# GAT layers: the last round of groups written out in the order in which its stages can follow the landing of their rows

## The chip, the cores and the metric

The kernel runs on one core of one Trainium2 chip. The metric is the device time of the whole program in microseconds. A core has five engines that run their own instruction streams in program order and wait for each other by semaphores: PE (TensorE, matrix products), DVE (VectorE), ACT (ScalarE), POOL (GpSimd) and SP (SyncE).

## The reference

The program is a stack of graph networks over 3125 nodes with 128 features and 100000 edges sorted by receiver. A GIN layer, an equivariant layer and an attention layer come first. The last part, which the change touches, is three GAT layers. Each computes, for its own weights:

```
h = x @ W;  al_s = h @ a_src;  al_d = h @ a_dst;  al_e = ea @ We @ a_edge
alpha = leaky_relu(al_s[src] + al_d[dst] + al_e, 0.2)
amax  = segment_max(alpha, dst);  ex = exp(alpha - amax[dst])
coef  = ex / (segment_sum(ex, dst) + 1e-16)
out   = segment_sum(h[src] * coef, dst) + bias        (then a norm, leaky_relu, the next layer)
```

Self loops are included; the kernel adds them in the node phase.

## The kernel before, in words

The edges are laid out in 832 tiles of 128 slots, sorted by receiver block (25 blocks of 125 nodes). Two tiles form a pair that belongs to one block, two pairs form a group, so a GAT layer has 208 groups of four tiles. `gat_messages` (L1936) handles one layer. For each tile POOL gathers 128 rows of the table h (with al_s in a further column) by an indirect DMA (`gathers`, L588), four to a group.

A running maximum and a running sum go from pair to pair. For group k the stages are these.

- ACT `index_stage` (L596): the row numbers of the senders as integers, for POOL.
- DVE `match` (L2082): a matrix `other` that tells for each slot and each node of the block whether the slot's receiver is another node. It doesn't need the rows.
- PE `turn` (L2033) transposes `other`; ACT `turn_over` (L1989) makes the one-hot `turned` from it.
- DVE `sources` (L2090) is the stage that waits for the gathered rows: al_s plus the edge logit, written twice.
- DVE `mask` (L2097), PE `turn_masked` (L2040), DVE `find` (L2105): the maximum for each node of the block.
- DVE `add_al_d` (L2110), `rectify_found` (L2116), `run_top` (L2121): the running maximum after the pair, in `node_terms`; `drops` (L2128) gives by how much it rose, ACT `scales` (L1996) the factor for the older sum.
- PE `spread_terms` (L2047): al_d and the maximum for each slot.
- DVE `edge_sums` (L2138), `edge_alphas` (L2143), `shifts` (L2148), ACT `exponentials` (L2001), DVE `weigh` (L2153): the weights, spread into a matrix.
- PE `sum_tiles` (L2058, by `sum_pairs`, L650): weights times rows. DVE `add_first` (L2160) and `add_second` (L2171) add the two pairs to the running sum.
- ACT `store` (L2006): the running sum and maximum into the block's place.

The order on each engine is written out by hand through `in_steps` (L111). It gets a list of stages with a lag. Step n runs each stage, in the order of the list, for group n - lag. With a ring of 8 (DEEP), steps 0 to 7 are straight code, steps 8 to 207 are 25 passes of a loop with 8 steps each (`Fori`, L128; the groups' numbers are register values there), and steps 208 to 215 drain the lags in straight code (L137). On DVE the lags run from 0 (`match`) over 1 (`sources`, `mask`) and 2 (`find` to `drops`), 3 (`edge_sums` to `shifts`) and 4 (`weigh`) to 5 (`add_first`, `add_second`), so that a stage mostly finds its input ready. PE has `turn` at 0, `turn_masked` at 1, `sum_tiles` at 4, `spread_terms` at 2. ACT has the index at 0, `turn_over` at 3, `store` at 8, `exponentials` at 6, `scales` at 5. POOL has the gathers alone.

Semaphores count groups from a credit of 8, so that `made(k)` means that group k's output is there and `free(k, ring)` that the buffer's last user is done. Buffers: rows and `other` 8 deep, `turned`, `source`, `run` and `scale` 4, `masked`, `weighted`, `top`, `alpha`, `weight`, `drop` and the sums' bank 2, the banks of the two transposes 1. After a layer's last group every engine meets at a barrier (L166), and the node phase begins (`Merge.dve`, L2205, for DVE's first operation).

Of the kernel before, what the change touches and what calls it, by code (L numbers as in the profile page):

```python
# [46 lines left out]
GROUPS = -(-MOST_PAIRS // GROUP_PAIRS)  # L47
# [12 lines left out]
def ds(start, size):  # L60
    return bass.ds(start.at if isinstance(start, Turn) else start, size)
# [14 lines left out]
RING = 4  # L76
DEEP = 8
# [4 lines left out]
def made(k):  # L82

    return k + (CREDIT + 1)


def free(k, ring=RING):

    return k + (CREDIT + 1 - ring)
# [18 lines left out]
    return isinstance(used, int) and used == 0  # L108


def in_steps(engine, count, stages, ring=RING):  # L111

    lead = -(-max(max(lag for lag, _ in stages), ring) // ring) * ring

    def step(n):
        for lag, stage in stages:
            if 0 <= n - lag < count:
                stage(n - lag, (n - lag) % ring, (n - lag) // ring)  # L120

    for n in range(lead):
        step(n)

    first, last = CREDIT + 1 - ring - max(lag for lag, _ in stages), CREDIT + ring
    registers = {c: engine.alloc_register(f"count{next(REGISTERS)}")
                 for c in range(max(first, CREDIT + 1 - lead), last + 1)}
    with engine.Fori(lead // ring, count // ring) as i:  # L128
        for c, register in registers.items():
            engine.reg_mov(register, i * ring + c)  # L130
        for turn in range(ring):
            for lag, stage in stages:
                q = turn - lag
                stage(Turn(i, ring, q, registers), q % ring, i + q // ring)
    for register in registers.values():
        engine.free_register(register)
    for n in range(count // ring * ring, count + lead):  # L137
        step(n)


def in_turns(engine, low, high, stage, ring):
# [454 lines left out]
def index_stage(act, m, index, source, gathered, ready):  # L596

    def stage(k, s, used):
        if not is_new(used):

            act.wait_ge(gathered[s], used * (16 * GROUP))
            act.nop(nofuse=True)
        act.copy(index[:, s, :], source[:, ds(k * GROUP, GROUP)]).then_inc(ready, 1)
    return stage
# [1331 lines left out]
def gat_messages(nc, m, table):  # L1936
# [4 lines left out]
    with Phase(nc, f"gat{m.layer}") as ph:  # L1941
# [42 lines left out]
        @block.scalar  # L1984
        def _(act):
            for s in (index_ready, turned_ready, scale_ready, exp_ready, first_stored, stored):
                act.sem_inc(s, CREDIT)

            def turn_over(k, s, used):  # L1989
                s = s % RING  # L1990
                act.wait_ge(other_turned, made(k))
                act.wait_ge(terms_spread, free(k))
                act.activation(turned[:, s, :, :], turned_bank[0:LANES, :, :], ACT.Copy, bias=1.0, scale=-1.0)\  # L1993
                    .then_inc(turned_ready, 1)

            def scales(k, s, used):  # L1996
                act.wait_ge(drop_ready, made(k))
                act.wait_ge(added, free(k))
                act.activation(scale[:, s % RING, :], drop[:, s % 2, :], ACT.Exp).then_inc(scale_ready, 1)

            def exponentials(k, s, used):  # L2001
                act.wait_ge(shift_ready, made(k))
                act.wait_ge(weighted_ready, free(k, 1))
                act.activation(weight_bank[:, 0:GROUP], weight[:, s % 2, :], ACT.Exp).then_inc(exp_ready, 1)

            def store(k, s, used):  # L2006
                for p in range(GROUP_PAIRS):
                    b = act.value_load(m.receiver_block[0:1, ds(k * GROUP_PAIRS + p, 1)], min_val=0,
                                       max_val=BLOCKS - 1)
                    if p == 0:  # L2010
                        act.wait_ge(added, made(k))
                        act.nop(nofuse=True)

                    act.wait_ge(*((stored, free(k, 1)) if p == 0 else (first_stored, made(k))))
                    act.nop(nofuse=True)
                    act.copy(m.acc[:, ds(b, 1), 0:D + 1], run[:, s % RING, p, :])  # L2016
                    act.copy(m.top[:, ds(b, 1)], m.node_terms[:, ds(k * GROUP_PAIRS + (p + 1), 1), 0])\
                        .then_inc(first_stored if p == 0 else stored, 1)

            in_steps(act, GROUPS, [(0, index_stage(act, m, index, m.sender, gathered, index_ready)),  # L2020
                                   (3, turn_over), (8, store), (6, exponentials), (5, scales)], DEEP)

        @block.gpsimd
        def _(pool):
# [3 lines left out]
        @block.tensor  # L2028
        def _(pe):
            for s in (other_turned, masked_turned, terms_spread, summed):  # L2030
                pe.sem_inc(s, CREDIT)

            def turn(k, s, used):  # L2033
                pe.wait_ge(other_ready, made(k))
                pe.wait_ge(turned_ready, free(k, 1))
                for j in range(GROUP):
                    last = pe.transpose(turned_bank[0:LANES, j, :], other[:, s, j, :], m.ident[:, :])  # L2037
                last.then_inc(other_turned, 1)

            def turn_masked(k, s, used):  # L2040
                pe.wait_ge(masked_ready, made(k))
                pe.wait_ge(found, free(k, 1))
                for j in range(GROUP):
                    last = pe.transpose(masked_bank[0:LANES, j, :], masked[:, s % 2, j, :], m.ident[:, :])  # L2044
                last.then_inc(masked_turned, 1)

            def spread_terms(k, s, used):  # L2047
                pe.wait_ge(top_ready, made(k))
                pe.wait_ge(turned_ready, made(k))
                pe.wait_ge(shift_ready, free(k, 2))  # L2050
                pe.nop(nofuse=True)
                for j in range(GROUP):
                    last = pe.matmul(spread(s % 2)[:, j, :], turned[:, s % RING, j, :],  # L2053
                                     m.node_terms[:, ds(k * GROUP_PAIRS + (1 + j // PAIR), 1), :], start=True,
                                     stop=True)
                last.then_inc(terms_spread, 1)

            def sum_tiles(k, s, used):  # L2058
                pe.wait_ge(weighted_ready, made(k))
                pe.wait_ge(added, free(k, 2))  # L2060
                sum_pairs(pe, lambda j: weighted[:, s % 2, j, :], lambda j: rows[:, s, j, 0:D + 1], sums_of_pair, s)\
                    .then_inc(summed, 1)

            in_steps(pe, GROUPS, [(0, turn), (1, turn_masked), (4, sum_tiles), (2, spread_terms)], DEEP)

        @block.vector
        def _(dve):
# [103 lines left out]
            def add_second(k, s, used):  # L2171
# [5 lines left out]
            in_steps(dve, GROUPS, [  # L2177
                (1, sources), (2, find), (0, match), (2, add_al_d), (3, edge_sums), (1, mask), (2, rectify_found),
                (3, edge_alphas), (4, weigh), (2, run_top), (3, shifts), (5, add_first), (2, drops),
                (5, add_second)], DEEP)  # L2180


class Merge:
# [330 lines left out]
```

## Time and profile before

| what | value |
|---|---|
| median of 3 runs | 7780.38 us (7778.92 to 7783.39) |
| the profiled execution, whole time | 7781.67 us |
| its span, first to last instruction | 7780.0 us |
| granted TensorE clock, mean over the span | 0.777 |
| busy: PE / DVE / ACT / POOL | 5323.1 / 5422.5 / 2236.5 / 5517.1 us |
| gathers of the three GAT layers (L591) | 2496, mean 944 ns |

Times in the rows are microseconds from the span's start, unless marked ns. PEld is TensorE's weight load, which stands ahead of its matmuls and overlaps them. "Granted clock" 1.0 is 2.4 GHz, 0.5 is 1.2 GHz. A timeline row gives start, duration, engine, line, operation, output and inputs, the number of merged instructions, and in brackets how long the engine had been idle and what released it ("issue" is nothing that the profile shows).

### The profile page before, as it was taken

What the parts mean: (1) busy time and instruction counts of PE and PEld (TensorE: products, weight loads), DVE (VectorE), ACT (ScalarE), POOL (GpSimd) and SP (SyncE); (2) the same over time, 40 slices, a digit from 0 to 9 for tenths busy, and PEclk for the clock granted to TensorE, in tenths of its full rate; (3) what the DMA queues carried; (4) which work ended last, traced back from release to release, by engine and by line L of the source; (5) the groups of instructions that cost most, each with busy time, mean ns of one, the idle gap of its engine ahead of it and who ended that gap; (6) DMA issues with size and microseconds to landing.
All of it is one profiled execution on the core that took longest, in us unless ns stands there. A gap on an engine that the chain in (4) does not pass through costs nothing. (4 is left out here: it accounts for less than half of the span.)

```text
span 7780.0 us, 155319 instructions
## 1 busy us (share of the span) xinstructions
PE 5323.1 (68%) x27545; PEld 4214.2 (54%) x27546; DVE 5422.5 (70%) x17374; ACT 2236.5 (29%) x9078; POOL 5517.1 (71%) x5788
## 2 busy tenths in 40 slices
PE   0399714444478888866666477777688888677776
PEld 0155313333344444555555477776578777576775
DVE  9999822222278888766666677777677777677776
ACT  1288600000021111222222233333333333333333
POOL 5777777777657777567777477777477776577774
PEclk9999855555578888789999778888677777688887
DMA  1000021111111111133333222222122222122221
GB/s 75 6 7 7 7 76 53 53 53 53 47 48 51 51 51 51 43 99 105 105 105 105 69 55 55 55 55 55 45 54 54 54 54 50 49 55 55 55 55 42
DMA packets 210121, 430.19 MB, mean 55 GB/s; under 512 B 96110, under 2 KB 112073, under 8 KB 208766
## 3 DMA queue, kind: packets, MB, share of 16 engines
q0 software_dynamic: 198080, 392.29, 18.9%
q1 hardware_dynamic: 11560, 31.55, 1.1%
q14 instruction: 315, 2.58, 0.1%
q10 hardware_dynamic: 144, 3.41, 0.1%
q8 instruction: 22, 0.36, 0.0%
HBM read 402.34 MB, written 24.53 MB: 55 GB/s over the span
## 5 line engine op out<-in xcount | busy, mean ns | idle before, releaser
L591 POOL DMA_INDIRECT gat_rows<-gat_table,gat_index x2496 | 2355.3, 944 | 968.4 <-issue 693.6
L591 POOL DMA_INDIRECT attention_rows<-attention_table,attention_index x832 | 786.2, 945 | 344.9 <-issue 253.0
L591 POOL DMA_INDIRECT equivariant_rows<-equivariant_table,equivariant_index x832 | 809.2, 973 | 307.7 <-issue 246.6
L591 POOL DMA_INDIRECT gin_rows<-in_x,gin_index x832 | 794.3, 955 | 267.5 <-issue 252.3
L395 POOL DMA_INDIRECT edges_by_receiver<-record,index x781 | 762.5, 976 | 285.6 <-issue 237.2
L653 PE MATMUL gat_sums<-gat_rows,gat_weighted 128*125 128x129 f32 x4992 | 944.2, 349 | 22.2 <-DVE gat_weighted L2156 11.2
L653 PE MATMUL gin_sums<-gin_rows,gin_onehot 128*125 128x128 f32 x1664 | 424.4, 434 | 758.9 <-DMA gin_rows<-in_x,gin_index 740.2
L2037 PE MATMUL gat_turned_bank<-ident,gat_other 128*125 128x128 f32 x2496 | 534.1, 346 | 593.1 <-DVE gat_other L2085 591.1
L653 PEld LDWEIGHTS gat_sums<-gat_rows,gat_weighted 128*125 128x125 f32 x4992 | 845.7, 254 | 97.2 <-DVE gat_weighted L2156 92.9
L653 PEld LDWEIGHTS gin_sums<-gin_rows,gin_onehot 128*125 128x125 f32 x1664 | 363.9, 322 | 819.3 <-DMA gin_rows<-in_x,gin_index 800.7
L2053 PEld LDWEIGHTS gat_terms_bank<-node_terms,gat_turned 125*128 125x128 f32 x4992 | 756.8, 231 | 0.0
L2037 PEld LDWEIGHTS gat_turned_bank<-ident,gat_other 128*125 128x125 f32 x2496 | 400.5, 229 | 634.8 <-DVE gat_other L2085 632.6
L2053 PE MATMUL gat_terms_bank<-node_terms,gat_turned 125*128 (+1 forms) x4992 | 718.3, 266 | 0.0
L2016 ACT COPY acc<-gat_run 125x129 f32 x1248 | 375.1, 301 | 1138.0 <-DVE gat_run L2173 810.5
L564 PE MATMUL order_spread<-tile_hot,slot_hot 128*128 128x416 f16 x3128 | 574.4, 339 | 120.9 <-ACT slot_hot L438 118.4
L1993 ACT ACTIVATE gat_turned<-gat_turned_bank 125x512 f32<-125x512 f32 x624 | 372.3, 597 | 914.0 <-PE gat_turned_bank L2037 905.3
L644 DVE TENSOR_TENSOR acc<-acc,gin_sums 125x128 f32 x416 | 119.4, 287 | 735.8 <-PE gin_sums L653 695.0
L2044 PE MATMUL gat_masked_bank<-ident,gat_masked 128*125 128x128 f32 x2496 | 544.9, 353 | 57.0 <-DVE gat_masked L2101 50.3
L653 PE MATMUL equivariant_sums<-equivariant_message,equivariant_onehot 128*125 128x256 f32 x1664 | 553.0, 490 | 2.3 <-DVE acc L644 2.3
L564 PEld LDWEIGHTS order_spread<-tile_hot,slot_hot 128*128 128x128 f16 x3128 | 294.6, 97 | 400.4 <-DVE tile_hot L539 142.8
L2044 PEld LDWEIGHTS gat_masked_bank<-ident,gat_masked 128*125 128x125 f32 x2496 | 417.9, 238 | 161.6 <-DVE gat_masked L2101 159.4
L653 PEld LDWEIGHTS equivariant_sums<-equivariant_message,equivariant_onehot 128*125 128x125 f32 x1664 | 373.8, 235 | 242.8 <-issue 176.3
(387 smaller groups left out, 10566.7 us busy)
## 6 DMA issues: line engine op xcount, KB each, us to landing
gat_rows<-gat_table,gat_index POOLq DMA_INDIRECT x2496
gin_rows<-in_x,gin_index POOLq DMA_INDIRECT x832, 2.5
equivariant_rows<-equivariant_table,equivariant_index POOLq DMA_INDIRECT x832, 2.5
attention_rows<-attention_table,attention_index POOLq DMA_INDIRECT x832
edges_by_receiver<-record,index POOLq DMA_INDIRECT x782, 2.1
records<-edges_by_receiver SPq DMA_DIRECT2D x1, 6400.0 KB, 19.2
gat_table<-h SPq DMA_DIRECT2D x12, 383.8 KB
edges_by_receiver<-records SPq DMA_DIRECT2D x1, 3328.0 KB, 20.9
```

Of the source, the lines that this page charges most:

```text
L395: pool.indirect_dma_start(out=table[:, :], out_offset=bass.IndirectOffsetOnAxis(ap=index[:, k % FILL_RING, c:c + 1], axis=0), in_=record[: ...
L564: last = pe.matmul(spread[:, v, h, 0:half], slot_hot[:, s, v, :], tile_hot[:, s, h * half:(h + 1) * half], start=first, stop=final)
L591: pool.indirect_dma_start(out=rows[:, j, :], out_offset=None, in_=table, in_offset=bass.IndirectOffsetOnAxis(ap=index[:, j:j + 1], axis=0))\
L644: dve.tensor_tensor(sums, sums, sums_of_pair(s % 2, p), ALU.add)\
L653: last = pe.matmul(sums_of_pair(s % 2, j // PAIR), left(j), right(j), start=j % PAIR == 0, stop=j % PAIR == PAIR - 1)
L1993: act.activation(turned[:, s, :, :], turned_bank[0:LANES, :, :], ACT.Copy, bias=1.0, scale=-1.0)\
L2016: act.copy(m.acc[:, ds(b, 1), 0:D + 1], run[:, s % RING, p, :])
L2037: last = pe.transpose(turned_bank[0:LANES, j, :], other[:, s, j, :], m.ident[:, :])
L2044: last = pe.transpose(masked_bank[0:LANES, j, :], masked[:, s % 2, j, :], m.ident[:, :])
L2053: last = pe.matmul(spread(s % 2)[:, j, :], turned[:, s % RING, j, :], m.node_terms[:, ds(k * GROUP_PAIRS + (1 + j // PAIR), 1), :], start= ...
```

## The change

`in_steps` gets a parameter `arrivals`, one time for each stage. When it is given, the loop makes 24 passes instead of 25. All stage calls that are then left (on DVE 147, on PE 39, on ACT 52) are written out as straight code with constant group numbers, sorted by 5.0 us times the group number plus the stage's arrival. The three engines' lists in `gat_messages` get such times; `sources`, which waits for the rows, is the zero. Stages, waits and buffers are the same as before, and so are POOL's program and all other users of `in_steps`.

```diff
+GATHER_TIME = 5.0
-def in_steps(engine, count, stages, ring=RING):
+def in_steps(engine, count, stages, ring=RING, arrivals=None):
...
-    with engine.Fori(lead // ring, count // ring) as i:
+    rounds = count // ring - (arrivals is not None)
+    with engine.Fori(lead // ring, rounds) as i:
...
-    for n in range(count // ring * ring, count + lead):
-        step(n)
+    if arrivals is None:
+        for n in range(rounds * ring, count + lead):
+            step(n)
+        return
+    left = [(k * GATHER_TIME + arrival, i, k) for i, ((lag, _), arrival) in enumerate(zip(stages, arrivals))
+            for k in range(rounds * ring - lag, count)]
+    for _, i, k in sorted(left):
+        stages[i][1](k, k % ring, k // ring)
...
             in_steps(act, GROUPS, [(0, index_stage(act, m, index, m.sender, gathered, index_ready)),
-                                   (3, turn_over), (8, store), (6, exponentials), (5, scales)], DEEP)
+                                   (3, turn_over), (8, store), (6, exponentials), (5, scales)], DEEP,
+                     (-25.0, -14.0, 14.0, 5.4, 4.4))
...
-            in_steps(pe, GROUPS, [(0, turn), (1, turn_masked), (4, sum_tiles), (2, spread_terms)], DEEP)
+            in_steps(pe, GROUPS, [(0, turn), (1, turn_masked), (4, sum_tiles), (2, spread_terms)], DEEP,
+                     (-15.0, 1.2, 6.7, 4.0))
...
             in_steps(dve, GROUPS, [
                 (1, sources), (2, find), (0, match), (2, add_al_d), (3, edge_sums), (1, mask), (2, rectify_found),
                 (3, edge_alphas), (4, weigh), (2, run_top), (3, shifts), (5, add_first), (2, drops),
-                (5, add_second)], DEEP)
+                (5, add_second)], DEEP,
+                     (0.0, 2.2, -16.0, 3.0, 4.6, 0.4, 3.3, 4.9, 5.9, 3.6, 5.2, 7.8, 3.85, 8.3))
```

## Rows read from the trace of the kernel before

**Rows 1.** Stretches: us, busy time of PE, PEld, DVE, ACT, POOL, PEclk, DMA share, GB/s.

```profile
5559.20:6598.90 1039.70, 885.87 (x4935) 818.72 (x4935) 808.93 (x3295) 347.20 (x1632) 784.91 (x832) 0.74 0.22 54
5493.40:5514.60 21.20, 13.86 (x61) 13.00 (x60) 10.03 (x38) 4.98 (x29) 0.00 (x0) 0.50 0.00 0
```

**Rows 2.** Timeline, layer 3: one DVE step that nothing holds.

```profile
7702.03 0.15 DVE L2094 TENSOR_TENSOR gat_source<-gat_rows,edge_logit 128x4 f32<-128x4 f32 x1
...
7704.94 1.15 PE L653 MATMUL gat_sums<-gat_rows,gat_weighted 128*125 128x129 f32 x8
...
7705.53 0.34 DVE L2173 SCALAR_TENSOR_TENSOR gat_run<-gat_run,gat_scale,gat_sums 125x129 f32<-125x129 f32 x1
7705.79 0.16 DVE L2094 TENSOR_TENSOR gat_source<-gat_rows,edge_logit 128x4 f32<-128x4 f32 x1
```

**Rows 3.** Timeline, end of layer 1.

```profile
5490.86 0.94 POOL L591 DMA_INDIRECT gat_rows<-gat_table,gat_index  x1 [0.30 <-issue]
...
5493.44 0.16 DVE L2094 TENSOR_TENSOR gat_source<-gat_rows,edge_logit 128x4 f32<-128x4 f32 x1 [0.70 <-DMA gat_rows<-gat_table,gat_index]
...
5495.37 0.68 DVE L2101 SCALAR_TENSOR_TENSOR gat_masked<-gat_other,gat_own 128x500 f32<-128x500 f32 x1
...
5496.10 0.92 PEld L2044 LDWEIGHTS gat_masked_bank<-ident,gat_masked 128*125 128x125 f32 x4 [1.11 <-DVE gat_masked L2101]
...
5496.90 1.84 PEld L653 LDWEIGHTS gat_sums<-gat_rows,gat_weighted 128*125 128x125 f32 x8
...
5503.47 1.83 PEld L2053 LDWEIGHTS gat_terms_bank<-node_terms,gat_turned 125*128 125x128 f32 x8
...
5505.50 0.16 DVE L2140 TENSOR_TENSOR gat_alpha<-gat_source,gat_terms_bank 128x4 f32<-128x4 f32 x1 [2.76 <-PE gat_terms_bank L2053]
5505.77 0.16 DVE L2145 SCALAR_TENSOR_TENSOR gat_alpha<-gat_alpha 128x4 f32<-128x4 f32 x1
...
5508.72 0.17 ACT L2004 ACTIVATE gat_weight_bank<-gat_weight 128x4 f32<-128x4 f32 x1
...
5509.79 1.78 PEld L653 LDWEIGHTS gat_sums<-gat_rows,gat_weighted 128*125 128x125 f32 x8 [1.33 <-DVE gat_weighted L2156]
5509.79 2.08 PE L653 MATMUL gat_sums<-gat_rows,gat_weighted 128*125 128x129 f32 x8 [1.03 <-DVE gat_weighted L2156]
...
5512.12 0.35 DVE L2167 SCALAR_TENSOR_TENSOR gat_run<-gat_run,gat_scale,gat_sums 125x129 f32<-125x129 f32 x1 [1.67 <-PE gat_sums L653]
5512.57 0.35 DVE L2173 SCALAR_TENSOR_TENSOR gat_run<-gat_run,gat_scale,gat_sums 125x129 f32<-125x129 f32 x1
5513.14 0.30 ACT L2016 COPY acc<-gat_run 125x129 f32 x1 [1.29 <-DVE gat_run L2173]
...
5514.62 0.19 DVE L2205 TENSOR_TENSOR gat_nodes_peak<-own,top 125x25 f32<-125x25 f32 x1 [1.70 <-PEq L166]
```

**Rows 4.** Timeline, end of layer 2.

```profile
6598.92 0.16 DVE L2094 TENSOR_TENSOR gat_source<-gat_rows,edge_logit 128x4 f32<-128x4 f32 x1 [1.01 <-DMA gat_rows<-gat_table,gat_index]
...
6619.86 0.19 DVE L2205 TENSOR_TENSOR gat_nodes_peak<-own,top 125x25 f32<-125x25 f32 x1 [1.70 <-PEq L166]
```

**Rows 5.** Timeline, end of layer 3: last gather and node phase.

```profile
7701.95 0.95 POOL L591 DMA_INDIRECT gat_rows<-gat_table,gat_index  x1 [0.30 <-issue]
...
7723.86 0.19 DVE L2205 TENSOR_TENSOR gat_nodes_peak<-own,top 125x25 f32<-125x25 f32 x1 [1.69 <-PEq L166]
```

**Rows 6.** Timeline, start of layer 1: running maximum and spread.

```profile
4467.41 0.22 DVE L2123 TENSOR_TENSOR_SCAN node_terms<-reset,node_terms,gat_top 125x2 f32<-125x2 f32 x1 [0.48 <-DVE gat_top L2118]
...
4467.91 1.82 PEld L2053 LDWEIGHTS gat_terms_bank<-node_terms,gat_turned 125*128 125x128 f32 x8
```

**Rows 7.** Timeline, end of layer 3: spread at full clock.

```profile
7709.50 0.97 PEld L2053 LDWEIGHTS gat_terms_bank<-node_terms,gat_turned 125*128 125x128 f32 x8
...
7710.67 0.16 DVE L2140 TENSOR_TENSOR gat_alpha<-gat_source,gat_terms_bank 128x4 f32<-128x4 f32 x1 [0.25 <-PE gat_terms_bank L2053]
```

**Rows 8.** Timeline, layer 3: the head of the loop's last pass.

```profile
7672.43 0.16 DVE L2094 TENSOR_TENSOR gat_source<-gat_rows,edge_logit 128x4 f32<-128x4 f32 x1 [5.26 <-issue]
```

## The prediction

> **What bounds the kernel now.** I read the granted clock and the busy time by stretch first, then the timeline at the end of each GAT layer, then what each operation there waits for. In a layer the gathers set the pace: 832 of them in 1039.7 us, 1.25 us each, 5.0 us for a group of four [rows 1]. PE and DVE have room in that: a whole DVE step takes 3.76 us when nothing holds it (7702.03 to 7705.79) [rows 2]. So no order of the stages inside a layer changes its pace unless the engines fall behind 5.0 us. What the change can reach is the end: from the landing of the last group's rows to the first DVE operation of the node phase. Layer 1: rows at 5493.44, node phase at 5514.62, 21.2 us [rows 3]. Layer 2: 6598.92 to 6619.86, 20.9 us [rows 4]. Layer 3: its last gather starts at 7701.95 [rows 5]; in layer 1 the rows were there 2.58 us after that start (5490.86 to 5493.44) [rows 3], so they land at about 7704.5, and the phase begins at 7723.86, 19.4 us. Together 61.5 us.
>
> **What the change does.** It executes nothing more or less. DVE, PE and ACT leave the loop one round earlier; what is left (on DVE 147 stages, groups 195 to 207) is written out by 5.0 k + arrival. POOL's order is untouched, no DMA is moved. Sorting the arrivals gives the DVE cycle for group k: sources(k), shifts(k-1), mask(k), weigh(k-1), find(k), add_first(k-1), add_al_d(k), rectify(k), add_second(k-1), run_top(k), drops(k), match(k+4), edge_sums(k), edge_alphas(k), then sources(k+1). PE: turn(k+3), turn_masked(k), sum_tiles(k-1), spread_terms(k). Before, edge_sums(k) stood two steps behind sources(k). Now it stands ahead of sources(k+1). The engines execute in order, so one group's whole latency must fit into one period.
>
> **The price of one cycle at half clock (1.2 GHz)**, starts counted from sources(k). source_again follows 0.08 later, and a dependent small operation comes 0.27 after its source (5505.50 to 5505.77): mask 0.35. The masked transposes follow 0.73 later (5495.37 to 5496.10): 1.08. sum_tiles(k-1) goes onto PE 0.80 behind them (5496.10 to 5496.90): 1.88. add_first(k-1) waits for it, 2.33 (5509.79 to 5512.12): 4.21 [rows 3]. find(k) (estimate: starts at 2.4, is over by 3.1) lies beside that. But add_al_d(k) is queued behind add_first(k-1): 0.26 later, 4.47 (the spacing 7705.53 to 7705.79 [rows 2]). rectify 4.74, add_second 4.81 (estimate 0.07 behind), run_top 5.07. From run_top to the weight load of spread_terms 0.50 (4467.41 to 4467.91) [rows 6]: 5.57. edge_sums 2.03 later (5503.47 to 5505.50) [rows 3]: 7.60, edge_alphas 7.87, sources(k+1) 7.99. Drops and match hide under the spread; the two copies of store hide on ACT.
>
> **At full clock (2.4 GHz)** two terms shrink. The sums take 1.15 instead of 2.08 on PE [rows 2, 3], so 2.33 becomes 1.40, and the spread's 2.03 becomes 1.17 (7709.50 to 7710.67) [rows 7]. The cycle is 7.99 - 0.93 - 0.86 = 6.2 us (6.1 with the shorter transposes; I take 6.13). Against a landing every 5.0, DVE loses 1.13 us a group at full clock and 2.99 at half. Without the wait of add_first the full-clock cycle would be about 5.2, still no catching up.
>
> **The entry.** In the old order, when sources(199) is due, only groups up to 194 are added, 3.76 us after sources(198). The new list puts ahead of sources(199): add_first(195), weigh(196) with its sums, add_first(196), edge_sums to weigh(197) with its sums, add_first(197), then rectify, run_top, spread and edge_sums of 198. At full clock, from sources(198): sums(195) begin at 2.91 (7702.03 to 7704.94) [rows 2], add_first(195) 4.31, add_second 4.76 (0.45 later, 5512.12 to 5512.57 [rows 3]), match(200) 5.02, weigh(196) 5.70 (0.68 long), sums(196) 6.5 behind turn(200), add_first 7.9, add_second 8.35, match(201) 8.6, edge_sums(197) 9.3, alphas 9.55, shifts 9.8. The exponential comes 0.37 later (0.15 long plus 0.22, the gap between 5512.57+0.35 and ACT's 5513.14), the sums 1.07 after that (5508.72 to 5509.79): 11.25. add_first(197) 12.65, run_top(198) 13.5, spread 14.0, edge_sums 15.2, sources(199) 15.6. Its rows are there at 5.0, so DVE enters 10.6 us late. At half clock three sums (0.93 each), the spread (0.86) and slower transposes make that 14.3. Nothing recovers it: the cycle is longer than 5.0.
>
> **The tail.** From sources(207): edge_alphas 7.87 at half clock, shifts 8.14, exponential 8.51, sums 9.58, add_first 11.91, add_second 12.36, next phase 2.05 later (5512.57 to 5514.62) [rows 3]: 14.4. At full clock 11.6.
>
> **The sum.** From landing of group 207 to the node phase: all at full clock 10.6 + 8 x 1.13 + 11.6 = 31.2 us a layer, three layers 93.7, less 61.5: +32. All at half clock 14.3 + 8 x 2.99 + 14.4 = 52.6, three layers 158, less 61.5: +96. A loss even at the cheap end. For the clock: layer 2, where DVE waits for rows, was granted 0.74 on average (half the time at the lower level), and the drain of layer 1, with a wait between sums and sums, 0.50 throughout [rows 1]. The new cycle has such waits in every group, so I take three quarters of the groups at half clock (cycle 7.5), an entry midway (12.4) and a tail at half (14.4): 12.4 + 8 x 2.5 + 14.4 = 46.8 a layer, 140.5 in all, +79. The profiled execution took 7781.67 (span 7780.0), 1.3 above the median of 7780.38; 7781.67 + 79 - 1.3 = 7859 us.
> The Trainium skill (TensorE: Matmul & The Clock Gate, section "HAM oscillation — how this bites in real kernels") says that waits between bursts of matmuls send PE back to its throttled rate. By that rule alone the sum would be the +96 end. The row of the drain agrees (0.50), that of layer 2 only partly.
>
> **Side costs at nothing.** POOL: gather(k) wants sum_tiles(k-8). Group 207's first gather starts 33 us after rows 199 landed, sums(199) come some 23 us after, 10 us of cover. index(207) stands on ACT behind scales(201); with DVE 17 us late there it comes at +22 and is wanted at +23, so cover is thin; a stall would only delay rows that DVE isn't ready for. The loop's jump back: DVE once stood 5.26 us with nothing to wait for at a loop head (7672.43) [rows 8]. One of 25 such jumps a layer goes. Only in layer 3 was it still felt, 1.3 us at the last group (7705.79 against 7704.5) [rows 2].
> The Trainium skill (Runtime: NRT & Kernel Launch, section "Instruction fetch mechanics") holds that a taken branch breaks the sequential prefetch of code and that this speaks for unrolling. The row agrees with the stall. By this rule the change would gain 1.3 us in the sum above instead of nothing.
>
> **Rivals.**
> (A) Faster: the list keeps pace with the landings and the backlog at the entry costs nothing. Mechanism: only group 207's own latency follows its landing, 11.6 to 14.4 us instead of 20.5; three layers win 19 to 27. Time 7758. For: the arrival times step by 5.0, the measured pace, and DVE has 1.2 us to spare per group. Against: the waits of the cycle above, each of which has its row. It decides the other way once a cycle is longer than 5.0.
> (B) No change: entry late by 10.6 but a cycle of 5.0 or less at full clock (if add_first doesn't hold find's successors): 10.6 + 11.6 = 22.2 a layer, +5. Time 7786.
> (C) Slower, but the clock stays full: +32, 7813. For: with DVE late there is no wait for rows, which was the wait in layer 2. Against: PE's work of a 3.76 us step is spread over 6.1 us, with two waits inside.
> (D) Half clock throughout, or POOL held as well: +96 or more, 7877 and up.
>
> **Chances.** Forecast (7825 to 7870) 0.50, C 0.18, D 0.13, B 0.09, A 0.10. A measurement tells about 0.2% (15.6 us) from no change: faster 0.10, same 0.09, slower 0.81. The range runs from B's 7785 to 7890, a little over D; A and the ends beyond are left out. The likeliest case's own range is 7825 to 7870.
>
> **What would show it.** In the profile after: sources(199) some 10 to 14 us behind its rows in each layer; the spacing of sources from group 199 on 6 to 8 us instead of 5.0; DVE idle before add_first released by PE's sums, and before edge_sums released by spread_terms; 40 us or more from the last rows to the node phase; POOL's pace unchanged at 1.25. I am wrong if sources(207) starts within 2 us of its landing, or if the spacing is 5.0 or less: then A or B holds. Spacings of 6.1 with PE granted 1.0 would be C.

## The result and the profile after

The changed kernel takes 7868.51 us (median of 5 runs, 7861.97 to 7873.09); the kernel before, on the same chip, 7781.66 (5 runs, 7778.92 to 7786.03). Ratio 1.011, 95% interval 1.0096 to 1.0123: slower, by 87 us. The forecast was 7859 with a range of its own of 7825 to 7870. The span grew by 84.2 us (7780.0 to 7864.2). In this section and the next, a line number of DVE is 12 or 13 higher than in the kernel before, one of PE or POOL 10 or 11.

**One cycle.** The timeline of the kernel after, layer 1, from sources(199) to sources(200), DVE and PE.

```profile
5467.56 0.16 DVE L2106 TENSOR_TENSOR gat_source<-gat_rows,edge_logit 128x4 f32<-128x4 f32 x1
...
5467.98 0.68 DVE L2113 SCALAR_TENSOR_TENSOR gat_masked<-gat_other,gat_own 128x500 f32<-128x500 f32 x1
...
5468.71 0.92 PEld L2055 LDWEIGHTS gat_masked_bank<-ident,gat_masked 128*125 128x125 f32 x4 [0.88 <-DVE gat_masked L2113]
...
5469.51 1.84 PEld L663 LDWEIGHTS gat_sums<-gat_rows,gat_weighted 128*125 128x125 f32 x8
...
5470.04 0.69 DVE L2119 TENSOR_REDUCE gat_top<-gat_masked_bank 125x2 f32<-125x512 f32 x1 [0.79 <-PE gat_masked_bank L2055]
5471.90 0.35 DVE L2179 SCALAR_TENSOR_TENSOR gat_run<-gat_run,gat_scale,gat_sums 125x129 f32<-125x129 f32 x1 [1.18 <-PE gat_sums L663]
5472.17 0.15 DVE L2124 TENSOR_TENSOR gat_top<-gat_top,node_terms 125x2 f32<-125x2 f32 x1
...
5472.81 0.22 DVE L2135 TENSOR_TENSOR_SCAN node_terms<-reset,node_terms,gat_top 125x2 f32<-125x2 f32 x1
5473.14 1.78 PEld L2064 LDWEIGHTS gat_terms_bank<-node_terms,gat_turned 125*128 125x128 f32 x8 [1.79 <-issue]
5473.17 1.83 PE L2064 MATMUL gat_terms_bank<-node_terms,gat_turned 125*128 125x2 f32 x8 [1.52 <-DVE node_terms L2135]
...
5475.12 0.16 DVE L2152 TENSOR_TENSOR gat_alpha<-gat_source,gat_terms_bank 128x4 f32<-128x4 f32 x1 [0.97 <-PE gat_terms_bank L2064]
5475.39 0.16 DVE L2157 SCALAR_TENSOR_TENSOR gat_alpha<-gat_alpha 128x4 f32<-128x4 f32 x1
5475.49 0.16 DVE L2106 TENSOR_TENSOR gat_source<-gat_rows,edge_logit 128x4 f32<-128x4 f32 x1
```

Read the brackets: DVE stands three times in one cycle, for the masked transposes (0.79), for the sums (1.18) and for the spread (0.97). Each time it waits for something that it fed only two or three stages earlier (mask for find, weigh for add_first, run_top for edge_sums), and each time sources(200), whose rows have long landed, is queued behind. Note the second wait: add_al_d(199) (L2124) needs only find, but starts 0.27 after add_first(198). The cycle is 7.93 us; the rows come every 5.0.

**The waits.** The view of waits of DVE, last group of sources in the loop to the node phase of layer 1; columns: waiting, released by, us in total, times, longest. First the kernel after (5451 to 5544), then the kernel before (5451 to 5515).

```profile
DVE gat_run L2179 <- PE gat_sums L663: 15.6, 12, 2.4
...
DVE gat_alpha L2152 <- PE gat_terms_bank L2064: 9.6, 10, 1.6
...
DVE gat_top L2119 <- PE gat_masked_bank L2055: 7.1, 9, 0.8
```

```profile
DVE gat_alpha L2140 <- PE gat_terms_bank L2053: 6.4, 5, 2.8
DVE gat_source L2094 <- issue: 5.0, 1, 5.0
...
DVE gat_run L2167 <- PE gat_sums L653: 1.7, 1, 1.7
```

Waits for PE take 32.3 us after, in a stretch of 93 us, against 8.1 before, in 64 us.

**The three ends.** Timeline of the kernel after: sources(198) and (207) and the node phase of layer 1 (sources(199) stands above), then sources(207) and the node phase of layers 2 and 3, with the last gather of each layer on POOL [rows 3 to 5].

```profile
5451.01 0.16 DVE L2106 TENSOR_TENSOR gat_source<-gat_rows,edge_logit 128x4 f32<-128x4 f32 x1 [0.27 <-DMA gat_rows<-gat_table,gat_index]
...
5490.01 0.94 POOL L601 DMA_INDIRECT gat_rows<-gat_table,gat_index  x1 [0.75 <-ACT gat_index L613]
...
5493.75 0.94 POOL L601 DMA_INDIRECT gat_rows<-gat_table,gat_index  x1 [0.30 <-issue]
...
5529.91 0.16 DVE L2106 TENSOR_TENSOR gat_source<-gat_rows,edge_logit 128x4 f32<-128x4 f32 x1
...
5543.32 0.19 DVE L2218 TENSOR_TENSOR gat_nodes_peak<-own,top 125x25 f32<-125x25 f32 x1 [1.70 <-PEq L176]
...
6626.41 0.94 POOL L601 DMA_INDIRECT gat_rows<-gat_table,gat_index  x1 [0.30 <-issue]
...
6660.75 0.16 DVE L2106 TENSOR_TENSOR gat_source<-gat_rows,edge_logit 128x4 f32<-128x4 f32 x1
...
6675.32 0.19 DVE L2218 TENSOR_TENSOR gat_nodes_peak<-own,top 125x25 f32<-125x25 f32 x1 [1.70 <-PEq L176]
...
7758.46 0.94 POOL L601 DMA_INDIRECT gat_rows<-gat_table,gat_index  x1 [0.30 <-issue]
...
7793.93 0.16 DVE L2106 TENSOR_TENSOR gat_source<-gat_rows,edge_logit 128x4 f32<-128x4 f32 x1
...
7808.14 0.19 DVE L2218 TENSOR_TENSOR gat_nodes_peak<-own,top 125x25 f32<-125x25 f32 x1 [1.70 <-PEq L176]
```

With rows there 2.58 us after the last gather starts [rows 3], the ends are 5496.33, 6628.99 and 7761.04, and the node phase follows 47.0, 46.3 and 47.1 later: 140.4 us against 61.5 before. The index of group 207 also held POOL a little (0.75 us idle where 0.30 is usual; in layers 2 and 3 1.31 and 1.37), 2.5 us in all, by which these ends come later: 78.9 + 2.5 = 81.4. Another 2.5 us were there before the first GAT gather (4453.47 before, 4455.93 after), where both kernels are the same. In the 14 traces of this document, whose code is the same up to there, that first gather comes anywhere from 4448.0 to 4457.5, so 2.5 us is within the scatter between executions and no effect of the change. That makes 83.9 of 84.2.

**The clock.** Stretches of the kernel after, columns as in [rows 1]: layer 1, the last rows to the node phase, and three of its cycles.

```profile
5496.30:5543.30 47.00, 28.45 (x122) 25.86 (x122) 22.40 (x83) 8.76 (x41) 0.00 (x0) 0.54 0.00 1
5505.90:5529.90 24.00, 14.91 (x63) 13.54 (x62) 11.81 (x46) 4.09 (x19) 0.00 (x0) 0.50 0.00 0
```

PE runs at 1.2 GHz in nearly all of it. From the last rows to the node phase, layers 2 and 3 were granted 0.55 and 0.56.

### The profile page after: what moved, and what is told of

It is laid out like the page before. It is cut to its first block and busy times, and to the rows that moved or that the text cites. A ratio compares the mean times of both kernels' runs of the same rounds, so it can differ in the third digit from the quotient of the medians.

```text
span 7864.2 us, 154980 instructions
## 1 busy us (share of the span) xinstructions
PE 5300.0 (67%) x27545; PEld 4202.1 (53%) x27546; DVE 5440.8 (69%) x17374; ACT 2238.9 (28%) x9078; POOL 5516.8 (70%) x5788
## 5 line engine op out<-in xcount | busy, mean ns | idle before, releaser
L2055 PE MATMUL gat_masked_bank<-ident,gat_masked 128*125 128x128 f32 x2496 | 544.0, 353 | 87.6 <-DVE gat_masked L2113 81.4
L549 DVE TENSOR_SCALAR tile_hot<-order_ramp_bank,tile 128x832 f16<-128x832 f16 x782 | 506.5, 648 | 1.4 <-PE order_spread L574 1.4
```

Of the source, the lines that this page charges most:

```text
L549: dve.tensor_scalar(tile_hot[:, s, :], tile_ramp, tile[:, ds(c, 1)], None, ALU.is_equal)\
```

## The experiments

Theory T: an engine executes its list in order; sorting by arrival puts each consumer right behind its producer, so one group's whole latency becomes the period, and what decides is which stage stands behind which wait. Rivals: the straight code itself (its size, its fetching), the throttled PE whatever the order, or POOL.

The second column has, in brackets, the median of the kernel before, which ran beside each of them; it differs by up to 4.2 us from one group of runs to the next, so the ratio is what to compare.

| run | us (kernel before, beside it) | ratio to before, 95% interval | forecast |
|---|---|---|---|
| straight, old order | 7777.95 (7779.07) | 0.9997 [0.9988, 1.0007] | 7775 to 7785 |
| sorted, drain only | 7797.75 (7779.07) | 1.0024 [1.0015, 1.0034] | 7797 |
| sorted, two rounds | 7933.16 (7779.07) | 1.0197 [1.0181, 1.0213] | 7933 |
| adds later | 7822.3 (7779.07) | 1.0056 [1.004, 1.0071] | 7834 |
| edges later | 7832.45 (7776.89) | 1.0073 [1.0057, 1.0088] | 7790 to 7815 |
| + turn_over later | 7854.51 (7781.08) | 1.0095 [1.0079, 1.011] | 7812 to 7822 |
| + turn, store later | 7821.63 (7779.42) | 1.0052 [1.0037, 1.0068] | 7795 to 7805 |
| drain by 3.0 | 7790.51 (7776.89) | 1.0016 [1.0007, 1.0025] | 7772 to 7785 |
| drain by 2.0 | 7772.41 (7776.89) | 0.9995 [0.9986, 1.0004] | 7768 to 7775 |
| + store later | 7775.93 (7781.08) | 0.9992 [0.9983, 1.0001] | 7770 to 7772 |
| drain packed | 7769.73 (7781.08) | 0.9986 [0.9977, 0.9995] | 7762 to 7769 |
| rows first | 7768.39 (7779.42) | 0.9987 [0.9978, 0.9996] | 7764 to 7768 |

### Is it the straight code, or its order?

```diff
-    left = [(k * GATHER_TIME + arrival, i, k) for ...
+    left = [(k + lag, i, k) for ...
```

> The last round is straight code as in the changed kernel, but its stages stand in the old step order. Theory (order: DVE, which executes in order, must fit one group's whole latency into one period, 7.7 us against rows every 5.0): with the old order nothing is lost, 7775 to 7785 us, sources of groups 199 to 207 spaced 5.0 us or less after they have caught up, 18 to 21 us from the last rows to the node phase. Rival fetch (straight code costs instruction fetches): 7868 us or close to it, with idle time released by nothing in the profile. Rival clock (PE runs slower, whatever the order): granted clock in the last 40 us as in the changed kernel and a time near 7868.

Measured 0.9997: the last round in straight code in its old order (147 stage calls on DVE, 39 on PE and 62 on ACT) costs nothing that can be told, so all of the 87 us is the order. The Trainium skill (Runtime: NRT & Kernel Launch, section "Instruction fetch mechanics") speaks for unrolling; one loop jump less a layer gave nothing measurable here, though [rows 8] show such a stall of 5.26 us. The trace shows why: the spacing of sources(198) and (199) fell from 9.8, 5.3 and 9.1 us in the three layers to 4.9, 5.7 and 5.1, but before, DVE had caught up to within 1.3 us by group 207 anyway, and the three ends take 60.9 us together against 61.5.

### How many groups?

```diff
-    rounds = count // ring - (arrivals is not None)
+    rounds = count // ring                                # drain only
+    rounds = count // ring - 2 * (arrivals is not None)   # two rounds
```

> The loop keeps its 25 passes; only the stages of the drain (groups 203 to 207 on DVE) are sorted by the arrival times. Theory: the entry into the new order is paid once (about 11.8 us late at sources(207), as measured at sources(199) in the changed kernel), the eight cycles that lose 2.7 us each are not, and the tail is the same 14.2 us: 26.0 us from the last rows to the node phase against 20.5, three layers +16 us, 7797 us. Rival entry (the whole loss arises once where the orders change): as slow as the changed kernel, 7868 us. Rival fetch (the extra straight round costs it): no loss, 7780 us.

> Two rounds instead of one are taken out of the loop and sorted: 16 groups in the new order before the last. Theory: eight more cycles, each 7.7 us where rows come every 5.0, so +21.6 us a layer, +65 us on the changed kernel, 7933 us; POOL is held by late row numbers more often, which costs nothing more because DVE is later still. Rival entry: 7868 us as before. Rival fetch: the loss doubles, 7955 us.

Both came out within 1 us. With the drain alone sorted, sources(207) starts 12.0, 12.3 and 12.7 us after its rows, and the ends take 26.2 to 26.9 us a layer. From the changed kernel, eight more groups a layer cost 64.7 us (7933.2 less 7868.5), 2.69 us each: the cycle of 7.7 less 5.0. In the trace of two rounds the spacing of sources is mostly 7.93 and otherwise 7.1 to 8.3 us and doesn't shrink with time: nothing recovers. What stops growing is the lateness, at 30 to 35 us from group 198 on, because POOL is now held as well, mostly some 3.2 us ahead of a group where 0.30 is usual: DVE is so late that POOL falls back to its pace.

### One wait less

add_first and add_second behind run_top of the next group (arrivals 8.7 and 8.75 instead of 7.8 and 8.3).

> The changed kernel with one pair of arrivals altered on DVE: add_first 8.7 and add_second 8.75 instead of 7.8 and 8.3, so that run_top(k) no longer stands behind add_first(k-1), which waits for PE's sums. Theory: at half clock add_al_d then starts 3.27 us after sources instead of 4.60 (find ends there), the spread begins when PE's sums are done, and the cycle falls from 7.93 to about 6.5; eight cycles and the entry win 11 us a layer: 7834 us. Rival fetch: 7868 us unchanged. Rival clock: unchanged too, since PE's work and its waits stay.

The kernel with the adds later, timeline in layer 1.

```profile
5478.17 0.69 DVE L2119 TENSOR_REDUCE gat_top<-gat_masked_bank 125x2 f32<-125x512 f32 x1 [0.79 <-PE gat_masked_bank L2055]
5478.96 0.16 DVE L2124 TENSOR_TENSOR gat_top<-gat_top,node_terms 125x2 f32<-125x2 f32 x1
...
5480.04 0.35 DVE L2179 SCALAR_TENSOR_TENSOR gat_run<-gat_run,gat_scale,gat_sums 125x129 f32<-125x129 f32 x1 [0.26 <-PE gat_sums L663]
...
5481.87 0.16 DVE L2152 TENSOR_TENSOR gat_alpha<-gat_source,gat_terms_bank 128x4 f32<-128x4 f32 x1 [0.17 <-PE gat_terms_bank L2064]
```

Two stages moved behind run_top, and in this cycle two of the three waits are nearly gone (1.18 to 0.26, 0.97 to 0.17); over the end of layer 1 DVE's waits for PE fall from 32.3 to 16.0 us. The cycle falls from 7.7 to 6.4 us on average (6.0 to 6.9). That undoes half of the loss (from 86.9 to 43.2 us behind the kernel before), more than forecast. In each layer the eight cycles and the entry give 11.9 us, 11 forecast; the tail gives 1.2 that the forecast had left out, and POOL is no longer held (2.5 us in all).

The clock can't have given all of it. Stretches from sources(199) to sources(207) in layer 3, columns as in [rows 1], first the kernel after, then the one with the adds later:

```profile
7732.17:7793.93 61.76, 40.54 (x183) 36.39 (x182) 34.23 (x127) 12.90 (x57) 19.80 (x21) 0.58 0.10 25
7699.31:7751.76 52.45, 44.32 (x184) 39.87 (x183) 35.41 (x126) 13.06 (x57) 21.78 (x24) 0.51 0.12 32
```

The clock granted to the faster one is lower (0.51 against 0.58), and its cycles still take 6.2 to 6.9 us where 7.93 is usual at 1.2 GHz. In layers 1 and 2 it was granted 0.60 and 0.63 against 0.55 and 0.58. It is the plainest evidence for T: same work, same straight code, same groups.

### One period more between stages

edge_sums to the adds later by a period or most of one, so that no stage waits for what the one ahead of it has fed (the arrivals moved by 4.1 to 5.9; `scales` stayed at 4.4):

```diff
-  DVE (0.0, 2.2, -16.0, 3.0, 4.6, 0.4, 3.3, 4.9, 5.9, 3.6, 5.2, 7.8, 3.85, 8.3)
+  DVE (0.0, 2.2, -16.0, 3.0, 8.9, 0.4, 3.3, 9.1, 10.6, 3.6, 9.3, 13.7, 3.85, 13.95)
-  PE (-15.0, 1.2, 6.7, 4.0)      ACT (-25.0, -14.0, 14.0, 5.4, 4.4)
+  PE (-15.0, 1.2, 11.3, 4.0)     ACT (-25.0, -14.0, 19.0, 9.8, 4.4)
```

> The changed kernel with one more period of 5.0 us between a group's spread and its edge_sums: the arrivals of edge_sums, edge_alphas, shifts, weigh and both adds (and on ACT and PE of exponentials, scales and sum_tiles) are 4.2 to 5.7 us later, so that DVE never waits on the spread that it has just fed, nor on the sums that it has just fed. Theory (the time went because one group's whole latency had to fit in one period): the cycle should fall from 7.7 us to between 5.3 (full clock) and 6.2 us (half clock), the lateness at the entry from 11.8 to some 5 us, and the tail grow from 14.1 to some 15.3: 24 to 30 us from the last rows to the node phase in each layer, 7790 to 7815 in all, so most of the loss of the changed kernel goes and a small one is left. Rival (the loss comes from the throttled TensorE or from the straight code itself, whatever the order): the cycle stays above 7 us and the time above 7840. Of the run with only the adds later (7822) this differs in the edge_sums: if the waits before edge_sums were already harmless there, both times are the same.

A miss: 7832. The cycle was as forecast, 5.3 to 6.3, but sources(199) came 15.2, 15.0 and 15.2 us after its rows in the three layers where I had 5.3 (the 13.9 of the next expectation counts back from the last rows, which POOL, held once more, brought 1.3 us late). DVE's and ACT's timeline at the entry shows where:

```profile
5448.43 0.60 ACT L2003 ACTIVATE gat_turned<-gat_turned_bank 125x512 f32<-125x512 f32 x1 [4.95 <-PE gat_turned_bank L2048]
...
5450.36 0.15 ACT L2014 ACTIVATE gat_weight_bank<-gat_weight 128x4 f32<-128x4 f32 x1
...
5450.69 0.67 DVE L2168 SCALAR_TENSOR_TENSOR gat_weighted<-gat_other,gat_weight_bank 128x500 f32<-128x500 f32 x1 [2.24 <-ACT gat_weight_bank L2014]
...
5458.53 0.68 DVE L2168 SCALAR_TENSOR_TENSOR gat_weighted<-gat_other,gat_weight_bank 128x500 f32<-128x500 f32 x1 [3.40 <-ACT gat_weight_bank L2014]
```

The exponential stands on ACT behind turn_over of a later group than it did in the loop, and that one waits for PE; between the two stands a store as well (5449.17 to 5450.35). Two runs followed it, on ACT first (turn_over at -9.9, store at 20.0), then with store at 20.5 and turn at -13.7 on PE.

> As the run with the edge_sums one period later, but ScalarE's list is changed: turn_over at -9.9 instead of -14.0 and store at 20.0 instead of 19.0. In that run the entry, not the cycle, was the cost: sources(199) started 13.9 us after its rows where I had put 5.3, and DVE stood 2.2 and 3.4 us before weigh, released by the exponentials; on ScalarE those had just run behind turn_over of a later group, which had waited 4.95 and 5.45 us for TensorE, and behind store. Theory: the exponential of a group is held on ScalarE by the turn_over sorted ahead of it. Then the two waits go, the entry falls from 13.9 to 8 to 10 us, the cycle stays at 5.6 to 6.2: 7812 to 7822. Rival: the wait only moves (turn_over late holds the transposes on TensorE and then the match or spread): no change, 7828 to 7836.

> As the run with turn_over at -9.9, with two lists brought in line with it: store at 20.5 (behind turn_over, not ahead of it) and on TensorE the transposes of a later group's indicators (turn) at -13.7 instead of -15.0, behind the masked transposes of the group at hand. In the run before, the entry had fallen from 13.9 to 5.3 us, but in every cycle turn stood on TensorE for turn_over (20.2 us in 7 times), the masked transposes queued behind it, and find waited 20.8 us in 9 times: cycle 8.1 us. Theory (each engine's list is in order, so what is queued behind a late wait is late too; with these moves only real dependences are left): entry about 5.3, cycle 5.4 to 6.2, tail about 15.4: 25 to 28 us from last rows to node phase, 7795 to 7805 in all. That is still behind the kernel before, as its cycle can't go under 5.0. Rival: with one more period between the stages another wait takes the place (cycle 7 or more): 7825 or more.

The first is a miss: the theory held for the entry, the rival's mechanism for the rest, and worse than it said. The entry of layer 1 fell to 5.4 us (rows at about 5454.4, sources(199) at 5459.79), but the cycle rose to 8.0 to 8.7 (six of the eight of layer 1), as turn now stood on PE for turn_over. The view of waits of this kernel, 5440 to 5560:

```profile
DVE gat_top L2119 <- PE gat_masked_bank L2055: 20.8, 9, 3.2
PE gat_turned_bank L2048 <- ACT gat_turned L2003: 20.2, 7, 3.7
```

The second brought the best of the three, 7821.6, yet not the 7800 forecast: turn now stands on PE for 1.1 us between the masked transposes (5475.37) and the sums (5477.24), which add_first waits for, DVE still stands 0.79 us for the masked transposes, and the cycle is 6.5 to 7.0 in six of the eight of layer 1 (the trace is of an execution of 7832.7 us, the slowest of the four). What each of these is worth was not separated. Whether a sorted list with a cycle of 5.0 exists stays open; none of the five tried over the last round reached it. The old order, with lags of whole steps, has it [rows 2].

### A better drain

Where the loop keeps its 25 passes, only groups 203 to 207 are in flight, and the rows of all but one are there: the gathers' 5.0 is the wrong spacing to sort by. DVE and PE sorted with 3.0 k or 2.0 k:

```diff
+def in_steps(engine, count, stages, ring=RING, arrivals=None, pace=5.0):
+    rounds = count // ring
+    left = [(k * pace + arrival, i, k) for ...
```

> The loop keeps its 25 passes as in the kernel before. Only what it leaves (the drain: groups 203 to 207 in flight) is sorted, and on DVE and PE by 2.0 k + arrival instead of 5.0 k + arrival, because at this point four of the five groups' rows are already there: the spacing that the sort should assume is the engines', not the gathers'. Now sources, find, run_top of group 207 stand ahead of most work of groups 204 to 206. Theory (what matters is that no stage stands directly behind the wait of its own group): 17 to 18 us from the last rows to the node phase instead of 20.5, three layers save 5 to 11 us: 7768 to 7775, ratio 0.9985 to 0.9995. Rival (any sorted drain makes the waits of one group stand in a row, as the drain sorted by 5.0 did with 7797.75): 7785 or more. Rival (the drain is bound by its last group's latency alone): no change, 7776 to 7782.

> As the run before it, sorted by 3.0 k + arrival on DVE and PE: sources(207) comes behind weigh(205) and the second add of 204, so it starts some 2 to 4 us later than its rows, but fewer groups are in flight between. Theory: the time lies between those of 2.0 and 5.0, near the kernel before: 7772 to 7785. If the spacing assumed in the sort does nothing as long as it isn't 5.0, both equal each other.

Against the kernel before beside them, the drains sorted by 5.0 and 3.0 take 18.7 and 13.6 us more and the one by 2.0 takes 4.5 us less, which can't be told from no change (its interval holds 1). The ends take 79.6, 74.2 and 55.3 us together. By 2.0 the time from last rows to node phase is 20.2, 17.5 and 17.6 us in the three layers, where it was 61.5 together before. 3.0 was slower than I forecast: sources(207) started 6.6, 5.7 and 9.6 us after its rows, not 2 to 4. What still stood in the trace of 2.0, layer 1:

```profile
5491.85 0.68 DVE L2168 SCALAR_TENSOR_TENSOR gat_weighted<-gat_other,gat_weight_bank 128x500 f32<-128x500 f32 x1 [1.08 <-ACT gat_weight_bank L2014]
5492.44 0.15 DVE L2106 TENSOR_TENSOR gat_source<-gat_rows,edge_logit 128x4 f32<-128x4 f32 x1
...
5502.90 0.35 DVE L2179 SCALAR_TENSOR_TENSOR gat_run<-gat_run,gat_scale,gat_sums 125x129 f32<-125x129 f32 x1 [1.52 <-PE gat_sums L663]
5503.16 0.67 DVE L2168 SCALAR_TENSOR_TENSOR gat_weighted<-gat_other,gat_weight_bank 128x500 f32<-128x500 f32 x1
```

weigh waits for an exponential that ACT ran behind a store; and the last weigh, whose exponential ended at 5502.34, is queued behind add_first(206). Then PE stands 1.23 us before the last sums. Hence:

```diff
-  ACT (-25.0, -14.0, 14.0, 5.4, 4.4)
+  ACT (-25.0, -14.0, 16.0, 5.4, 4.4)                 # store later
-  DVE (0.0, 2.2, -16.0, 3.0, 4.6, 0.4, 3.3, 4.9, 5.9, 3.6, 5.2, 7.8, 3.85, 8.3)   PE (-15.0, 1.2, 6.7, 4.0)
+  DVE (0.0, 1.65, -16.0, 2.1, 4.8, 0.4, 2.4, 4.9, 5.7, 2.7, 5.0, 7.8, 2.75, 7.95) PE (-15.0, 1.2, 6.0, 3.3)
```

> As the drain sorted by 2.0 k (7772.4), with store at 16.0 instead of 14.0 on ScalarE, so that the exponential of a group stands ahead of the store of the group two before it. In layer 1 of that run weigh(205) stood 1.08 us for the exponential behind such a store, with sources(207) queued behind it 3.9 us after its rows; in the others the exponential of group 207 was late by some 0.9 us for weigh(207), but add_first(206) held that anyway. Theory: layer 1 gains 1 to 2 us, the others nothing: 7770 to 7772. Rival: nothing at all, 7772 to 7773; the two can hardly be told apart here, the trace has to say it (the wait of weigh for the exponential gone or not).

> As the run before it (store at 16.0), and the DVE and PE lists of the drain rearranged by two rules: what feeds another engine stands ahead of what waits for one (weigh ahead of add_first of the group before, so that the sums follow each other on PE without a gap; find, add_al_d, rectify and run_top of group 207 ahead of edge_sums(206)), and no stage stands directly behind the operation it waits for. In the run by 2.0 k the last group took 16.2 us from sources(207) to the node phase, with weigh(207) 1.3 us late behind the wait of add_first(206) and find(207) 1.0 us late. Theory: sources(207) to the node phase falls from 16.2 to 14.2 to 15 us (its own latency at half clock is 14.4), from last rows to node phase 15.5 to 16.5 in layers 2 and 3: 7762 to 7769, ratio 0.9980 to 0.9990. Rival (the tail is bound by the work of PE at half clock, sums and spreads of five groups one behind the other, whatever DVE's order): no better than 7771.

Store alone changes nothing that can be told. Its trace has the wait of weigh in layer 1 gone and sources(207) 2.6 us after its rows instead of 3.9. The packed list takes 7769.73, 0.9986 [0.9977, 0.9995]: faster than the kernel before, by some 11 us (4 to 18 by the interval), and in the ratio as forecast. Its end of layer 2 takes 15.4 us (rows at 6593.25, node phase at 6608.61) against 20.9 in [rows 4]; layers 1 and 3 take 15.8 and 17.0, together 48.2 instead of 61.5. Rows of layer 2:

```profile
6600.93 0.67 DVE L2168 SCALAR_TENSOR_TENSOR gat_weighted<-gat_other,gat_weight_bank 128x500 f32<-128x500 f32 x1 [0.39 <-ACT gat_weight_bank L2014]
...
6601.52 0.34 DVE L2179 SCALAR_TENSOR_TENSOR gat_run<-gat_run,gat_scale,gat_sums 125x129 f32<-125x129 f32 x1
...
6603.32 0.67 DVE L2168 SCALAR_TENSOR_TENSOR gat_weighted<-gat_other,gat_weight_bank 128x500 f32<-128x500 f32 x1 [0.39 <-ACT gat_weight_bank L2014]
...
6604.00 0.35 DVE L2179 SCALAR_TENSOR_TENSOR gat_run<-gat_run,gat_scale,gat_sums 125x129 f32<-125x129 f32 x1
...
6606.11 0.35 DVE L2179 SCALAR_TENSOR_TENSOR gat_run<-gat_run,gat_scale,gat_sums 125x129 f32<-125x129 f32 x1 [1.30 <-PE gat_sums L663]
...
6608.61 0.19 DVE L2218 TENSOR_TENSOR gat_nodes_peak<-own,top 125x25 f32<-125x25 f32 x1 [1.69 <-PEq L176]
```

weigh now stands ahead of add_first. The last two add_first of the same layer in the run by 2.0:

```profile
6604.88 0.35 DVE L2179 SCALAR_TENSOR_TENSOR gat_run<-gat_run,gat_scale,gat_sums 125x129 f32<-125x129 f32 x1 [1.51 <-PE gat_sums L663]
...
6608.19 0.35 DVE L2179 SCALAR_TENSOR_TENSOR gat_run<-gat_run,gat_scale,gat_sums 125x129 f32<-125x129 f32 x1 [2.12 <-PE gat_sums L663]
```

Their waits of 1.51 and 2.12 became none and 1.30. Not all of the 7.1 us between the two runs' ends is shown to be the order: the packed ends were granted a clock of 0.71, 0.78 and 0.73, those by 2.0 0.61, 0.56 and 0.56. Even in one and the same order the clock of an end differs between executions (layer 1: 0.50 before, 0.67 with the round in straight code, 21.2 and 19.7 us). How much the clock gave was not separated. Last, with sources(207) and mask(207) at the very front (arrivals -0.4 and -0.32, the masked transposes at -0.1):

> As the packed drain (7769.7), with sources(207) and mask(207) at the very front of the drain, ahead of weigh(204) and the adds of 203, and the masked transposes of 207 ahead of sums(204) on PE. In that run sources(207) started 1.1, 0.9 and 2.3 us after its rows in the three layers, and the rest took 14.4 to 14.7 us, the group's own latency. Theory: these 4.3 us go, nothing else moves: 14.5 to 15 us a layer from last rows to node phase, 7764 to 7768. Rival: where DVE reaches this point before the rows it now stands, and weigh(204) with its sums is late by as much, so the gain is given back: 7769 to 7771.

The rival's mechanism held. sources(207) starts 0.0 to 1.2 us after its rows, but in layer 2 DVE now stands 1.04 us for them with weigh(204) queued behind, find(207) starts 4.6 us after sources(207) instead of 2.6, behind work of older groups, and the ends take 16.6, 16.7 and 17.8 us: no gain over the packed list (0.9987 against 0.9986).

## Why the prediction was right, point by point

- **What bounds the layer, what the change can reach:** right. The gathers kept their 944 ns, and all that the change moved lies between the last rows and the node phase.
- **The cycle at half clock:** right, 7.93 us against 7.99, term by term (counted from sources(199)): masked transposes 1.15 (1.08 forecast), add_first 4.34 (4.21), run_top 5.25 (5.07), spread 5.58 (5.57), edge_sums 7.56 (7.60). run_top to spread was 0.33, not 0.50 [rows 6]. add_al_d stands behind add_first as forecast, at 4.61 (4.47).
- **The cycle at full clock, a quarter of the groups:** wrong. No cycle of 6.13 appears. Of the 24 cycles of the three layers, 16 took 7.9 to 8.3 us, two 7.4 to 7.5 and six 7.1 to 7.2; in the short ones only the spread ran at 2.4 GHz, the sums at 1.2. The mean is 7.73, not 7.5: the term of 8 x 2.5 a layer was mis-sized by 1.8, 5.5 us in all.
- **The entry:** 11.7, 11.4 and 12.2 us late (without POOL's hold), 12.4 forecast. It ran mostly at full clock: granted 0.86, 1.00 and 0.70, and 16.5, 15.4 and 17.1 us from sources(198), 15.6 forecast for full clock. **The tail:** 13.4, 14.6 and 14.2, forecast 14.4.
- **The sum:** the three terms give 47.4, 47.4 and 48.2 a layer, 46.8 forecast; 143.0 less 61.5 is 81.5 instead of 79. That it comes so near is in part luck: the cycles were put 5.5 us too low, the entries 1.9 and the tails 1.0 too high. For the profiled execution the forecast was 7781.67 + 79 = 7860.7, and it took 7865.92: 2.5 of the 5.2 are from here, 2.5 from before the first GAT layer (the scatter told above). The rest of the 9.5 us is the step from there to the median: I took 1.3 off, and the median lies 2.6 above the profiled execution.
- **Side costs at nothing:** index(207) did hold POOL, 2.5 us in all; since DVE was not ready for those rows either, it cost nothing more, as forecast. The loop's jump: no gain that shows.
- **Rivals:** A and B fall, as sources comes at 7.7 us, not 5.0. C falls with the granted 0.54 to 0.56. D's cycle is what most groups had, but its entry of 14.3 was too long: 11.8 on average. The Trainium skill (TensorE: Matmul & The Clock Gate, section "HAM oscillation — how this bites in real kernels") would have given D's +96 by its rule alone; 16 of 24 cycles agree with it. Its case has waits for a DMA between the bursts; here PE waited for DVE, 1.52 us ahead of the spread in the cycle shown.

## What to carry to other kernels

On an engine that executes in order, a list sorted by when each stage could start put each stage behind its producer's wait here; the period was then the latency of one item. Keep lags between the stages of one item, and feed the other engines ahead of waiting for them (the packed list does so with weigh ahead of add_first, among other moves that were not tried one by one). Read every list against those of the other engines: three of the twelve runs (turn_over later, turn and store later, rows first) moved a wait to another queue or stage. When only a drain is reordered, try the pace of the engines as the spacing, not that of the arrivals (of the three tried here 2.0 was best), and expect no more than the last item's own latency leaves: 61.5 to 48.2 us in 7780.

## What the runs showed of the hardware

The clock changed inside one cycle. Timeline of PE in the kernel after, layer 1, a cycle of 7.12 us:

```profile
5485.03 1.93 PE L663 MATMUL gat_sums<-gat_rows,gat_weighted 128*125 128x129 f32 x8
5488.48 1.02 PE L2064 MATMUL gat_terms_bank<-node_terms,gat_turned 125*128 125x2 f32 x8 [1.52 <-DVE node_terms L2135]
5489.52 0.70 PE L2048 MATMUL gat_turned_bank<-ident,gat_other 128*125 128x128 f32 x4
```

The sums take their 1.93 us of 1.2 GHz; the spread, which starts 3.5 us after them, takes 1.02 where it takes 1.83 in the cycle shown at the start. The granted clock was 0.52 around the sums (5484.0 to 5487.0), 1.00 around the spread (5488.4 to 5490.3) and 0.50 over the next masked transposes and sums (5490.3 to 5494.2). So the mean clock of a stretch hides which operations had it. Nor did the order with fewer waits always get more of it: with the adds later it was 0.60, 0.63 and 0.51 in the three layers, against 0.55, 0.58 and 0.58 in the kernel after.
